# Mix matrices laid out for four tiles first, a new load order, and a last tile in bands: a conditional-mix and expert-FFN kernel

## The edit

The condition block is split into two loads (embedding, first weight and bias; then the rest), and chunk 0 of the projection is loaded between them, ahead of the weight table. Tiles 0 to 3 are laid out from PSUM; tiles 4 to 7 come from SBUF in eight copies on each of the two engines, four at the end of tile 0's slot and four in tile 1's; tiles 8 to 31 follow one slot later than before. On TensorE tile 1 is mixed ahead of the column sums, and one piece of tile 0 moves behind the aggregation. On VectorE the mix copies precede the bias columns, and the low part of chunk 0 is made after the column sums. At the end only tile 31 is projected in bands, its middle band inside the products of tile 30, which is projected in ordinary halves and finished last, in two halves.

```diff
-    EARLY = 8
+    FIRST_TILES, EARLY = 4, 8
 # loads
-            sp.dma_start(cond_sb[:, :], cond).then_inc(cond_in, 16)
-            sp.dma_start(wk_raw[:, :], wk).then_inc(wk_in, 16)
+            sp.dma_start(cond_sb[:, 0:FIRST], cond[:, 0:FIRST]).then_inc(cond_in, 16)
+            load_proj(0)
+            sp.dma_start(cond_sb[:, FIRST:], cond[:, FIRST:]).then_inc(mlp_in, 16)
+            sp.dma_start(wk_raw[:, :], wk).then_inc(wk_in, 16)
+            load_proj(1)
...
 # ScalarE
-            lay_out_mix(slice(0, EARLY), quadrants).then_inc(mixm_act, 1)
+            lay_out_mix(slice(0, FIRST_TILES), quadrants).then_inc(mixm_act, 1)
...
-            nc.scalar.copy(agg_late[late], ps_agg[late, :, SPT * EARLY:]).then_inc(agg_act, 1)
+            nc.scalar.copy(agg_late[late], ps_agg[late, :, SPT * FIRST_TILES:]).then_inc(agg_act, 1)
             scale_csum(1)
+            act.wait_ge(agg_act, 1)
+            for j, s in quadrants[0:4]:
+                late_mix(nc.scalar.copy, FIRST_TILES, EARLY, j, s)
...
-                if t <= 4:
-                    for j, s in quadrants[2 * t - 2:2 * t]:
-                        cp = late_mix(nc.scalar.copy, j, s)
-                    if t == 4:
+                if t == 1:
+                    for j, s in quadrants[4:8]:
+                        cp = late_mix(nc.scalar.copy, FIRST_TILES, EARLY, j, s)
+                    cp.then_inc(mixm_act, 1)
+                elif t <= 5:
+                    for j, s in quadrants[2 * t - 4:2 * t - 2]:
+                        cp = late_mix(nc.scalar.copy, EARLY, TILES, j, s)
+                    if t == 5:
                         cp.then_inc(mixm_act, 1)
 # VectorE
+            dve.wait_ge(proj_in[0], 16)
+            nc.vector.tensor_copy(proj_hi[:, 0, :, :], raw(0)).then_inc(proj_hi_done[0], 1)
...
-            dve.wait_ge(proj_in[0], 16)
-            nc.vector.tensor_copy(proj_hi[:, 0, :, :], raw(0)).then_inc(proj_hi_done[0], 1)
-            lo_proj(0)
...
+            dve.wait_ge(agg_mm, 1)
+            dve.wait_ge(mixm_zeroed, 1)
+            lay_out_mix(slice(0, FIRST_TILES), quadrants).then_inc(mixm_dve, 1)
             dve.wait_ge(abias_mm, 1)
...
-            dve.wait_ge(agg_mm, 1)
-            dve.wait_ge(mixm_zeroed, 1)
-            lay_out_mix(slice(0, EARLY), quadrants).then_inc(mixm_dve, 1)
...
-            dve.wait_ge(csum_mm, 1)
-            nc.vector.tensor_copy(csum_small, ps_csum_small).then_inc(csum_small_done, 1)
...
             lo_y(1)
+            dve.wait_ge(csum_mm, 1)
+            nc.vector.tensor_copy(csum_small, ps_csum_small).then_inc(csum_small_done, 1)
+            lo_proj(0)
...
+                    for j, s in quadrants[0:4]:
+                        late_mix(nc.vector.tensor_copy, FIRST_TILES, EARLY, j, s)
...
+                elif t == 1:
+                    for j, s in quadrants[4:8]:
+                        cp = late_mix(nc.vector.tensor_copy, FIRST_TILES, EARLY, j, s)
+                    cp.then_inc(mixm_dve, 1)
...
 # TensorE
             pe.wait_ge(h0_done, 1)
+            pe.wait_ge(mlp_in, 16)
             nc.tensor.matmul(ps_h1, w1, h0[:, :], start=True, stop=True).then_inc(h1_mm, 1)
...
-            first_tile(2, 0)
             pe.wait_ge(att_done, 1)
...
-            first_tile(2, 1)
+            first_tile(2, 0)
...
             mm.then_inc(agg_mm, 1)
+            first_tile(2, 1)
...
             mix(1)
+            pe.wait_ge(abias_done, SPT)
+            pe.wait_ge(proj_sum_done, 1)
+            pe.wait_ge(ones_set, 1)
+            for h in range(2):
+                mm = nc.tensor.matmul(ps_csum[:, h, :], ones[:, :], proj_sum[:, h, :], start=True, stop=True)
+            mm.then_inc(csum_mm, 1)
...
-                if t + 2 == EARLY:
-                    pe.wait_ge(mixm_act, 2)
-                    pe.wait_ge(mixm_dve, 2)
+                if t + 2 in (FIRST_TILES, EARLY):
+                    pe.wait_ge(mixm_act, 2 if t + 2 < EARLY else 3)
+                    pe.wait_ge(mixm_dve, 2 if t + 2 < EARLY else 3)
                 mix(t + 2)
...
+            project(LAST - 1, 0, 3 * C)
+            transpose_g(LAST - 2, ps_gT(LAST - 2), LAST - 1)
...
+            project_last(MID, ps_mid_last, 0, 3 * C).then_inc(proj_mm, 1)
+            lora_out(LAST - 2)
+            project(LAST - 1, 3 * C, LORA_AT)
+            transpose_g(LAST, ps_gT_last, LAST, start=True)
+            project(LAST - 1, LORA_AT, 6 * C).then_inc(proj_mm, 1)
+            project_last(OUTER, ps_outer_last, 0, 2)
             pe.wait_ge(gT_lo_done, LAST)
+            lora_last(ps_mid_base, mid).then_inc(mid_mm, 1)
+            project_last(OUTER, ps_outer_last, 2, 10)
+            transpose_g(LAST - 1, ps_gT(LAST - 1), TILES)
+            project_last(OUTER, ps_outer_last, 10, 3 * C)
+            lora_last(ps_outer_base, outer).then_inc(outer_mm, 1)
             pe.wait_ge(gT_lo_done, TILES)
+            for h in range(2):
+                lora_half(LAST - 1, h).then_inc(half_mm, 1)
```

More of the change, by code:

```diff
@@ L59, in adaln_ffn_program @@
         mixm = sb("mixm", [P, TILES, P])
-        agg_late = sb("agg_late", [P, NG, B - SPT * EARLY])
+        agg_late = sb("agg_late", [P, NG, B - SPT * FIRST_TILES])
         y_hi = sb("y_hi", [P, 2, C, P], F32R)
@@ L107, in columns @@
             return tile[:, at - n:at]
-        embT, w0, w1, w2, b2, b_router, b0, b1, sign, is_lo = (columns(n, cond_sb) for n in (B, P, P, K, K, E, 1, 1, 1, 1))
+        embT, w0, b0, w1, w2, b2, b_router, b1, sign, is_lo = (columns(n, cond_sb) for n in (B, P, 1, P, K, K, E, 1, 1, 1))
+        FIRST = B + P + 1
         at = 0
@@ L147, in route_scratch @@
             return [bank[:, first + n * E:first + (n + 1) * E] for n in range(5)]
[L151 to L167, removed]
+        ps_mid_last, ps_outer_last = ps_out(LAST)[:, 0, 0:HALF], ps_out(LAST)[:, 1, 0:HALF]
+        ps_small_last = ps_mid_last[:, SIDE:SIDE + 2 * SMALL].rearrange("p (h n) -> p h n", h=2)
+        ps_mid_base = ps_out(LAST)[:, 0, 0:2 * (HALF - SIDE)].rearrange("p (h n) -> p h n", h=2)[:, :, 0:SIDE]
+        ps_outer_base = ps_outer_last.rearrange("p (h n) -> p h n", h=2)
+        ps_gT_last = ps_y_all[:, LAST % 2, 256:256 + P]
+        ps_scratch_last = ps_out(LAST)[:, 0, :]
         def mid(row):
@@ L184, in adaln_ffn_program @@
         ps_agg = ps_o_all[:, 4:6, :].rearrange("p c (g b) -> p (c g) b", b=B)
-        cond_in, wk_in, b_row_in, const_in, lb_in = (sem(n) for n in ("cond_in", "wk_in", "b_row_in", "const_in", "lb_in"))
+        cond_in, mlp_in, wk_in = sem("cond_in"), sem("mlp_in"), sem("wk_in")
+        b_row_in, const_in, lb_in = sem("b_row_in"), sem("const_in"), sem("lb_in")
         proj_in = [sem(f"proj_in{c}") for c in range(C)]
@@ L208, in adaln_ffn_program, with late_mix @@
         out_mm, out_done = sem("out_mm"), sem("out_done")
+        half_mm, half_done = sem("half_mm"), sem("half_done")
         mid_mm, mid_done, outer_mm, outer_done = (sem(n) for n in ("mid_mm", "mid_done", "outer_mm", "outer_done"))
-        def late_mix(copy, j, s):
+        def late_mix(copy, first, end, j, s):
             q = slice(CH * s, CH * s + CH)
-            return copy(mixm[q, EARLY:TILES, q].rearrange("p t (g j) -> p j t g", j=OG)[:, j],
-                        agg_late[CH * j:CH * j + CH].rearrange("p g (t s) -> p s t g", s=SPT)[:, s])
+            weights = agg_late[CH * j:CH * j + CH, :, SPT * (first - FIRST_TILES):SPT * (end - FIRST_TILES)]
+            return copy(mixm[q, first:end, q].rearrange("p t (g j) -> p j t g", j=OG)[:, j],
+                        weights.rearrange("p g (t s) -> p s t g", s=SPT)[:, s])
         x_t = x.rearrange("(t p) d -> t p d", p=P)
@@ L229, in store, with load_proj @@
                 sp.dma_start(out_t[t], xs[:, t, :]).then_inc(stored, 16)
-            sp.dma_start(cond_sb[:, :], cond).then_inc(cond_in, 16)
-            sp.dma_start(wk_raw[:, :], wk).then_inc(wk_in, 16)
[L233 to L237, removed]
+            w = proj.shape[1] // C
+            def load_proj(c):
+                sp.dma_start(proj_raw[:, c, :], proj[:, c * w:(c + 1) * w]).then_inc(proj_in[c], 16)
+            sp.dma_start(cond_sb[:, 0:FIRST], cond[:, 0:FIRST]).then_inc(cond_in, 16)
+            load_proj(0)
+            sp.dma_start(cond_sb[:, FIRST:], cond[:, FIRST:]).then_inc(mlp_in, 16)
+            sp.dma_start(wk_raw[:, :], wk).then_inc(wk_in, 16)
+            load_proj(1)
+            sp.dma_start(const_sb[:, :], consts).then_inc(const_in, 16)
+            load_proj(2)
+            load_proj(3)
             load(1)
@@ L248, in _ @@
                 store(t)
+            xs_last = xs[:, LAST:TILES + 1, :].rearrange("p t d -> p (t d)")
             sp.wait_ge(mid_done, 1)
[L250 to L256, removed]
+            sp.dma_start(mid(out_t[LAST]), mid(xs_last)).then_inc(stored, 16)
+            sp.wait_ge(half_done, 1)
+            sp.dma_start(out_t[LAST - 1][:, 0:BH], xs[:, LAST - 1, 0:BH]).then_inc(stored, 16)
+            sp.wait_ge(stored, 16 * (TILES + 3))
```

(111 more changed lines are left out.)

## What the kernel has to compute

```python
att = softmax(gelu(gelu(cond @ W0 + b0) @ W1 + b1) @ W2 + b2)     # 128 x 8
agg_w = einsum('bk,koi->boi', att, weight); agg_b = att @ bias_k
y = einsum('boi,bih->boh', agg_w, x) + agg_b[:, :, None]          # x: 128 x 32 x 512
base = einsum('bsd,od->bso', y, W_base) + b_base
weights = sparsemax(einsum('bsd,ed->bse', y, W_router) + b_router)
h = einsum('bsd,edr->bser', y, lora_A)                            # E = 8, R = 16
out = x + base + einsum('bser,bse,ero->bso', h, weights, lora_B)
```

## Where the time went without the edit

| | |
|---|---|
| time, median of 3 | 185.69 us (185.65 to 187.1) |
| the profiled execution's own time | 186.14 us |
| its span | 184.6 us |
| TensorE busy | 178.1 us, 97% |
| VectorE, ScalarE, GpSimd busy | 110.6, 84.5, 98.4 us |
| share of TensorE in the chain that ended last | 92% |

### Profiler output for the unedited kernel

One profiled execution on the slowest core, in us unless ns is written; L12 is line 12 of the kernel. 1 busy time (PEld: TensorE's weight loads), 2 busy tenths in 40 slices (PEclk: granted clock), 3 DMA queues, 4 the chain that ended last, 5 costly groups with the idle time before them and its releaser, 6 DMA issues.

```text
span 184.6 us, 3416 instructions
## 1 busy us (share of the span) xinstructions
PE 178.1 (97%) x1239; PEld 172.2 (93%) x1239; DVE 110.6 (60%) x387; ACT 84.5 (46%) x182; POOL 98.4 (53%) x86
## 2 busy tenths in 40 slices
PE   7798999999999999999999999999999999999993
PEld 6556999999999999999999999999999999999892
DVE  1627889766556556655556656655556656655851
ACT  3545667766444444433444444433344434433300
POOL 8392998544444555544444555554444555557710
PEclk9999999999999999999999999999999999999998
DMA  5993004434233434443333433443323434221113
GB/s 137 350 353 119 14 5 129 128 100 119 96 87 131 130 114 128 129 127 96 99 86 125 128 117 128 128 127 88 113 84 118 131 116 128 75 71 57 57 60 114
DMA packets 18848, 21.42 MB, mean 116 GB/s; under 512 B 9264, under 2 KB 9904, under 8 KB 18832
## 3 DMA queue, kind: packets, MB, share of 16 engines
q1 hardware_dynamic: 10624, 19.29, 32.3%
q10 hardware_dynamic: 8208, 1.92, 4.6%
HBM read 10.98 MB, written 8.39 MB: 105 GB/s over the span
## 4 chain that ended last, share of the span: by engine, by line
PE 92%; DMA 3%; DVE 2%; issue 1%; SPq 0%; DVEq 0%
PE ps_o L638 56%; PE ps_y L623 15%; PE ps_o L649 11%; PE ps_o L580 4%; PE ps_o L701 3%; DMA proj_raw<-proj_dram 3%; PE ps_o L707 1%; PE ps_o L664 1%; PE ps_o L619 1%; DVE xs L531 0%; PE ps_o L605 0%; DVE g L510 0%; DVE xs L526 0%; DVE ps_o L507 0%; DVE hb L496 0%
## 5 line engine op out<-in xcount | busy, mean ns | idle before, releaser
L274 POOL TENSOR_TENSOR xs<-xs,ab_row 128x512 f32<-128x512 f32 x32 | 40.9, 1280 | 65.5 <-ACT ab_row L330 65.5
L638 PE MATMUL ps_o<-proj_hi,y_hi 128*128 128x324 f32 x232 | 56.2, 323 | 0.0
L638 PE MATMUL ps_o<-proj_lo,y_hi 128*128 128x324 f32 x232 | 53.5, 312 | 0.0
L638 PE MATMUL ps_o<-proj_hi,y_lo 128*128 128x324 f32 x232 | 53.1, 310 | 0.0
L277 POOL TENSOR_TENSOR xs<-xs,b_base 128x512 f32<-128x512 f32 x32 | 41.8, 1305 | 4.6
L531 DVE TENSOR_TENSOR xs<-ps_o,xs 128x512 f32<-128x512 f32 x30 | 20.8, 692 | 31.0 <-PE ps_o L649 31.0
L638 PEld LDWEIGHTS ps_o<-proj_hi,y_lo 128*128 128x128 f32 x232 | 39.1, 188 | 0.0
L330 ACT ACTIVATE ab_row<-csum,abias 128x512 f32<-128x512 f32 x32 | 23.2, 724 | 34.2 <-issue 34.1
L638 PEld LDWEIGHTS ps_o<-proj_lo,y_hi 128*128 128x128 f32 x232 | 38.4, 188 | 0.0
L321 ACT CAST y_hi<-ps_y 128x512 fp32r<-128x512 f32 x31 | 18.2, 586 | 43.5 <-PE ps_y L623 43.5
L638 PEld LDWEIGHTS ps_o<-proj_hi,y_hi 128*128 128x128 f32 x232 | 37.9, 189 | 0.0
(11 more groups left out here) (97 smaller groups left out, 185.6 us busy)
## 6 DMA issues: line engine op xcount, KB each, us to landing
xs<-x_in_dram SPq DMA_DIRECT2D x32, 256.0 KB, 3.0
out_dram<-xs SPq DMA_DIRECT2D x31, 256.0 KB, 2.0
proj_raw<-proj_dram SPq DMA_DIRECT2D x4, 388.0 KB, 5.6
gT_parts<-g_parts ACTq DMA_TRANSPOSE x28, 2.3
lb_raw<-lora_b_dram SPq DMA_DIRECT2D x1, 256.0 KB, 6.6
b_base<-b_row_dram SPq DMA_DIRECT2D x1, 256.0 KB, 7.1
cond_sb<-cond_dram SPq DMA_DIRECT2D x1, 206.0 KB, 2.6
wk_raw<-wk_dram SPq DMA_DIRECT2D x1, 192.0 KB, 2.7
```

Source lines behind the costliest of these rows:

```text
L274: nc.gpsimd.tensor_tensor(xs[:, t, :], xs[:, t, :], ab_row[:, t % 2, :], ALU.add).then_inc(x_ab_done, 1)
L638: mm = nc.tensor.matmul(ps_half(t, h), a[:, t % 2, c, :], b[:, c, h, :], start=(m < 2), stop=(m >= 6 * C - 2), skip_group_check=True)
```

## On the chip

The kernel now needs 2.2% more time.

The changed kernel took 189.83 us (median of 4, 189.08 to 189.9) against 185.67 us before: ratio 1.0215, 95% interval 1.0158 to 1.0272. Measured again beside the kernel before, it took 190.38 us against 185.15 us (ratio 1.0328, 1.0215 to 1.0441). The ratios compare the fast executions of both kernels alone, so they can differ a little from the ratio of the medians. The forecast was 184.7 us, so the sum is off by 5.1 us and has the wrong sign. The profiled execution took 189.85 us with a span of 188.1 us.

What follows compares the result with a forecast made beforehand. TensorE was taken to bound the kernel, never resting between 20 us and the tail. Terms -0.8 (start), -0.3 (layout), +0.6 (new wait) and -0.5 (tail) sum to -1.0 us: 184.7 us, range 183.5 to 185.8.

Steps and rivals of the forecast that it cites:

- the price of a copy: Later copies for tiles 4 to 7, eight more on each engine: about 0.2 us each.
- The new wait: TensorE at tile 0's gate or tile 4's mix: later copies exceed 0.2 us of slack, costing about 0.6 us.
- The strongest argument for the other side: Later copies cost over twice the figure beside GpSimd; tile 0's gate and tile 4's mix stall TensorE 2.5 us; 186.6 us.
- Start: Tile 0's first product: begins near 5.9 us instead of 6.72, about 0.8 us gained, half if the rate rises unchanged.
- Layout: Wait of 0.51 us ahead of tile 1's mix: fewer tiles laid out from PSUM, 0.3 us gained.
- Tail: Last 11.3 us: tile 31's middle band inside tile 30 hides two routing waits, 0.5 us gained.

## Review

### Why the prediction was wrong

**Main cause.** VectorE's first four copies for tiles 4 to 7 go from SBUF to SBUF while GpSimd adds in SBUF, and three of the four stand still until the running GpSimd instruction ends. They took 3.82 us, ahead of the routing of tile 1 and the gate of tile 0, and TensorE stood 4.06 us for that gate. With only those four copies reading PSUM instead, they took 0.88 us, TensorE stood 0.52 us, and the kernel took 186.27 us against 190.38 us for the changed kernel on the same chip; GpSimd worked beside these copies too. With GpSimd held back until the copies were done, they took 0.78 us; with the late layout undone (tiles 0 to 7 from PSUM, tiles 8 to 31 in their old slots) and the rest of the change kept, it took 184.75 us against 184.76 us before (ratio 1.001, 0.9972 to 1.0048), so the loss of the changed kernel comes from there. ScalarE's four copies of the same form, also from SBUF, took 1.01 us beside GpSimd's addition and 1.01 us with GpSimd held back, so it is VectorE's that suffer.

The Trainium skill says so too (SBUF — State Buffer, Who interferes with whom): a VectorE copy in a mode that uses both SBUF ports shares one pair of ports with GpSimd, whichever issues first holds it for its whole instruction, and "the other fully blocks". The trace agrees: three copies of 1.17 to 1.24 us end within 0.1 us of a GpSimd addition, and the one in a gap takes 0.19 us. That the copies run in such a mode no row shows by itself.

Not all of the stand is the copies'. The subtraction just ahead of them on VectorE, of two SBUF tensors, took 1.33 us beside GpSimd instead of 0.69 us before. With the late layout undone it took 1.47 us and TensorE stood 0.24 us, so alone it costs little. What is left with the four copies reading PSUM, a ratio of 1.0104 to the kernel before (0.9986 to 1.0221), is not resolved by the times.

**The step that failed** is the price of a copy. The new wait was put at 0.6 us because four later copies at "about 0.2 us each" would stand ahead of a gate that had 0.2 us to spare. No row of a copy between two SBUF tensors stood behind that price; the copies whose rows I had read had their source in PSUM (2.23 us for eight). It holds without GpSimd (0.80 us for four) and is nearly five times too low beside it. The place was right: I named the gate of tile 0, ready 0.2 us before TensorE takes it, as what the copies would make late. The strongest argument for the other side named GpSimd too, but at "over twice" the price and 186.6 us. The trace of the kernel before held the answer in rows that I did not use (VectorE, then GpSimd): two copies of 32x192 from SBUF took 1.74 us beside GpSimd's additions and 0.69 us where GpSimd stood idle, from 31.78 to 33.70 us.

```profile
22.92 0.69 DVE L547 TENSOR_TENSOR lb_lo<-lb_raw,lb_hi 128x512 fp32r<-128x512 f32 x1
...
26.47 1.74 DVE L214 COPY mixm<-agg_late 32x192 f32<-32x192 f32 x2
...
31.96 0.69 DVE L214 COPY mixm<-agg_late 32x192 f32<-32x192 f32 x2
```

```profile
26.14 1.44 POOL L277 TENSOR_TENSOR xs<-xs,b_base 128x512 f32<-128x512 f32 x1
...
30.48 1.30 POOL L277 TENSOR_TENSOR xs<-xs,b_base 128x512 f32<-128x512 f32 x1
33.70 1.28 POOL L274 TENSOR_TENSOR xs<-xs,ab_row 128x512 f32<-128x512 f32 x1 [1.92 <-ACT ab_row L330]
```

**What follows a stand was left out.** After 4.06 us without a product the granted clock was 0.51 from 29.6 to 33.0 us, ten products took 2.48 us instead of 1.50, and tile 4's mix 1.67 us instead of 1.05. The new waits of tile 0's gate and tile 4's mix were put at 0.6 us; from the mix of tile 3 to that of tile 5 the changed kernel lost 5.6 us (from 2.23 us ahead of the kernel before to 3.33 us behind it).

**Two smaller waits were not forecast.** With the column sums behind tile 1's mix, GpSimd's low part of chunk 3 came too late for tile 1's products, a wait of 0.41 us: from tile 2's mix to tile 3's it took 5.16 us instead of 4.46 us. That the order of the column sums is the reason is argued, not shown. Laying out tiles 8 to 31 one slot later made tile 8's mix wait 0.61 us on ScalarE; with the late layout undone that wait was gone.

**Start.** I put tile 0's first product at 5.9 us, a gain of 0.8 us; it came at 5.42 us, 1.30 us earlier than in the trace that I read. Part of that is chance: the same old start gave 5.99 us in another execution (with only the tail changed), and the new one 5.45 to 5.82 us in five others. By the mix of tile 3 the gain is not to be seen: that mix starts at 22.44 us with the late layout undone and the new start, and at 22.08 us with only the tail changed and the old start. This is read from single executions, in which the old start alone gave 22.08 and 23.64 us, and whether the new start gains anything stays open.

**Layout.** The wait ahead of tile 1's mix was to shrink by 0.3 us; it fell from 0.51 to 0.16 us. Right in this trace.

**Tail.** I forecast a gain of 0.5 us. From tile 31's mix to the end it took 14.07 us instead of 14.73 us, and with the tail alone changed 13.97 us, at a ratio of 0.9921 (0.9854 to 0.9988). Right in sign and, by the traces, in size.

### What to carry to other kernels

Price a VectorE instruction by rows with the same kind of operands and the same neighbour: here a copy between two SBUF tensors beside a busy GpSimd mostly cost the rest of a GpSimd instruction. The number of copies then counts for more than their size: four copies of 32x32 took 3.82 us, two of 32x192 took 1.74 us. Before putting work ahead of a chain that feeds TensorE, compare the slack at its end (0.2 us here) with the worst duration that the trace shows for that form, not the median. To avoid the meeting, read from PSUM while the data is still there. Holding GpSimd back left the kernel at 187.66 us, and moving the copies behind the gate left it at 188.0 us, against 184.76 us before: both only moved the wait. All late copies on ScalarE were not tried.

### Not expected of the hardware

- Between two copies of VectorE, GpSimd's next addition mostly starts first: copies that take 0.19 us in a gap alternated with additions of 1.26 to 1.55 us, so four cost 3.82 us, and eight in another place 5.08 us.
- The granted clock halved after a stand of TensorE in the middle of the kernel, and that stretch cost 1.0 us ahead of tile 4's mix and 0.6 us in it, on top of the stand of 4.06 us.
- The first products of the kernel differ from one execution to the next with the same instructions: the six products after the first two took 3.03 us and 3.54 us with the same start of 7.2 us, and the wait for chunk 0 was 1.20 us and 0.43 us with the same order of loads.
